# Exponentials behind the transpose for one of four attention batches

**Profiler page.** The page is one execution under the profiler, slowest core; times in us unless marked ns, Lnnn a source line. Parts: engine busy times, 40 slices in busy tenths (PEclk is TensorE's granted clock), DMA queues, the critical chain, the costliest instruction groups (busy, mean ns, idle before and its releaser), DMA issues.

```text
span 183.6 us, 4243 instructions; the slowest of 8 cores (183.2 to 183.6 us)
## 1 busy us (share of the span) xinstructions
PE 172.8 (94%) x1608; PEld 161.6 (88%) x1608; DVE 141.0 (77%) x382; ACT 114.8 (63%) x307; POOL 16.9 (9%) x30
## 2 busy tenths in 40 slices
PE   7799999999999999999999999999999999788970
PEld 7699999999999999999999899899989989566740
DVE  1497969445648589797885778689989999998993
ACT  3355756346735864349249679769479868899700
POOL 1000000000000001010000600010220200412122
PEclk9999999999999999999999999999999999999997
DMA  6895000841000000000000000000010000000012
GB/s 141 274 277 171 0 0 5 182 132 32 2 0 4 0 0 4 0 0 4 0 0 4 0 2 4 2 4 29 0 32 0 2 4 0 0 5 29 24 36 88
DMA packets 4820, 6.83 MB, mean 37 GB/s; under 512 B 576, under 2 KB 3392, under 8 KB 4800
## 3 DMA queue, kind: packets, MB, share of 16 engines
q1 hardware_dynamic: 4384, 6.04, 11.2%
q10 hardware_dynamic: 416, 0.52, 1.5%
HBM read 5.51 MB, written 1.05 MB: 36 GB/s over the span
## 4 chain that ended last, share of the span: by engine, by line
PE 86%; DMA 4%; DVE 4%; issue 2%; ACT 1%; POOL 1%; POOLq 0%; SPq 0%; DVEq 0%
PE gate_bank L410 64%; PE gate_bank L611 6%; PE gate_bank L636 4%; PE gate_bank L600 4%; DMA stage<-adjT 4%; PE gate_bank L527 3%; PE gate_bank L658 1%; PE gate_bank L545 1%; DVE r_tanh L1009 1%; PE gate_bank L620 1%; POOL rstd L1113 1%; ACT r_tanh L784 1%; DVE move L1023 0%; DVE x L1053 0%; ACT adjT_hi L693 0%
## 5 line engine op out<-in xcount | busy, mean ns | idle before, releaser
L410 PE MATMUL gate_bank<-aT_parts,w_hi 128*128 128x256 f32 x288 | 50.6, 284 | 0.0
L410 PEld LDWEIGHTS gate_bank<-aT_parts,w_hi 128*128 128x128 f32 x288 | 40.7, 189 | 0.6 <-ACT r_tanh L707 0.4
L410 PE MATMUL gate_bank<-aT_parts,w_lo 128*128 128x256 f32 x144 | 28.4, 280 | 0.0
L410 PEld LDWEIGHTS gate_bank<-aT_parts,w_lo 128*128 128x128 f32 x144 | 21.9, 188 | 0.0
L784 ACT ACTIVATE r_tanh<-r_tanh,stat 128x256 f32<-128x256 f32 x32 | 16.1, 505 | 4.9 <-DVE stat L1009 4.7
L707 ACT ACTIVATE r_tanh<-gate_bank,bias_r 128x256 f32<-128x256 f32 x24 | 10.1, 472 | 12.6 <-PE gate_bank L410 12.5
L410 PE MATMUL gate_bank<-rhT_parts,u_hi 128*128 128x256 f32 x96 | 17.4, 283 | 0.0
L784 ACT ACTIVATE z_tanh<-z_tanh,stat 128x256 f32<-128x256 f32 x32 | 15.9, 503 | 0.0
L1009 DVE CUSTOM_DVE_ANT_0 r_tanh<-gate_bank,mask 128x256 f32<-128x256 f32 x32 | 12.4, 417 | 3.7 <-PE gate_bank L600 3.7
L410 PEld LDWEIGHTS gate_bank<-rhT_parts,u_hi 128*128 128x128 f32 x96 | 13.8, 188 | 0.0
L707 ACT ACTIVATE gate_bank<-gate_bank,bias_v 128x256 f32<-128x256 f32 x24 | 9.7, 444 | 6.1 <-PE gate_bank L410 5.8
(11 more groups left out here) (152 smaller groups left out, 452.6 us busy)
## 6 DMA issues: line engine op xcount, KB each, us to landing
out<-x SPq DMA_DIRECT2D x8, 128.0 KB, 2.0
x<-x SPq DMA_DIRECT2D x3, 256.0 KB, 9.6
spare_a<-w4T SPq DMA_DIRECT2D x1, 512.0 KB, 7.4
spare_b<-w3T SPq DMA_DIRECT2D x1, 512.0 KB, 8.7
spare_a<-w5T SPq DMA_DIRECT2D x1, 512.0 KB, 9.5
hT<-xT SPq DMA_DIRECT2D x2, 256.0 KB, 9.5
spare_b<-u3T ACTq DMA_DIRECT2D x1, 256.0 KB, 2.6
x<-x ACTq DMA_DIRECT2D x1, 256.0 KB, 7.3
```

Source lines behind the costliest of these rows:

```text
L410: last = nc.tensor.matmul(psum, left_at(left[l], c), right_at(right[r], c), start=(start and n == 0), stop=(stop and n == wanted[-1]), ski ...
```

**Starting point.**

- median of 3 runs: 186.39 us (186.31 to 186.54)
- profiled execution's own time: 185.38 us
- its span, slowest core (all cores): 183.6 us (183.2 to 183.6)
- busy: TensorE, VectorE, ScalarE, GpSimd: 172.8, 141.0, 114.8, 16.9 us
- granted TensorE clock, mean per core: 0.994 to 0.999

**Task.**

```python
for _ in range(3):                       # gated graph network on x of 32 x 256 x 256
    a_in = a_out = adj @ h;  av = concat(a_in, a_out)
    z = sigmoid(lin(av, w3) + lin(h, u3));  r = sigmoid(lin(av, w4) + lin(h, u3))
    hv = tanh(lin(av, w5) + lin(r * h, u5))
    h = (1 - z) * h + z * hv
x = layernorm(x + h)
q, k, v = x @ Wq + bq, x @ Wk + bk, x @ Wv + bv          # 8 heads of 32
scores = q @ k.T / sqrt(32) + (1 - adj) * -1e9
out = softmax(scores) @ v
x = layernorm(x + out @ Wo + bo)
```

**Change tried.** For batch 2 the turned scores go through the exponential, where for the others the exponentials are turned. GpSimd subtracts the row's extremum from the masked scores (`shift`, `shift2`), `turn` transposes the differences, ScalarE's `copy` takes the exponential on the way out of PSUM (all eight heads on ScalarE, four before), and the sums come from a product of the turned exponentials with ones (`tot`), inverted over all 256 columns on VectorE (`inv`). For batch 2 `exp`, `exp2`, `rcp`, `fan`, `tri` and `spread` fall away. The lists of all engines are put in a new order, for the other batches too; the lists' ends and the parts with batch 2 are shown.

```diff
-COPIER = ("AVAVAVAA", "AVAVAVAA", "AVAVAVAV", "AVAVAVVV")
+COPIER = ("AVAVAVAA", "AVAVAVAA", "AAAAAAAA", "AVAVAVVV")
+TURNED_FIRST = (2,)
 TENSOR_ORDER
-    x1:30 o:10 o:11 ol:10 ol:11 q:30 k:30 vv:30 turn:20 turn:21 turn:22 score:30 tri:20 turn:23 mix:20
-    turn:30 turn:31 score:21 turn:32 turn:33 tri:30 mix:30 turn:24 score:31 turn:25 turn:26 turn:27
-    tri:21 turn:34 mix:21 turn:35 o:20 turn:36 ol:20 turn:37 ol:21 tri:31 mix:31 o:30 ol:30 ol:31
+    ol:10 ol:11 turn:20 q:30 k:30 turn:21 vv:30 turn:22 turn:23 score:30 tot:20 mix:20 turn:30 score:21
+    turn:31 turn:32 turn:24 turn:33 turn:25 tri:30 mix:30 turn:26 turn:27 score:31 tot:21 mix:21 turn:34
+    o:20 turn:35 turn:36 ol:20 turn:37 ol:21 tri:31 mix:31 o:30 ol:30 ol:31
 SCALAR_ORDER
-    exp2:16 k_hi:20 exp:17 exp2:17 copy:14 copy:16 q_hi:20 copy:17 spread:11 oT_hi:11 x1T_hi:30 exp:20
-    exp2:20 exp:21 exp2:21 exp:22 q_hi:30 k_hi:30 exp2:22 exp:23 exp2:23 copy:20 copy:22 spread:20
-    exp:30 exp2:30 exp:31 exp2:31 exp:32 exp2:32 copy:30 exp:33 exp2:33 exp:24 exp2:24 copy:32 exp:25
-    spread:30 exp2:25 exp:26 exp2:26 exp:27 exp2:27 copy:24 exp:34 exp2:34 copy:26 exp:35 exp2:35 exp:36
-    spread:21 exp2:36 exp:37 exp2:37 copy:34 spread:31
+    x1T_hi:30 q_hi:30 k_hi:30 copy:20 copy:21 copy:22 copy:23 exp:30 exp2:30 exp:31 exp2:31 exp:32
+    exp2:32 copy:30 exp:33 exp2:33 copy:32 copy:24 spread:30 copy:25 copy:26 copy:27 exp:34 exp2:34
+    exp:35 exp2:35 exp:36 exp2:36 exp:37 exp2:37 copy:34 spread:31
 VECTOR_ORDER
-    mask:22 mask2:22 stats2:10 mask:23 moments2:10 mask2:23 var2:10 q_lo:30 y2:11 k_lo:30 v:30 rcp:20
-    copy:21 stats2:11 mask:30 mask2:30 mask:31 copy:23 mask2:31 mask:32 mask2:32 moments2:11 var2:11
-    oT:20 mask:33 mask2:33 copy:31 mask:24 mask2:24 rcp:30 mask:25 copy:33 mask2:25 norm2:10 mask:26
-    mask2:26 oT:30 mask:27 mask2:27 mask:34 mask2:34 mask:35 rcp:21 copy:25 copy:27 mask2:35 mask:36
-    mask2:36 mask:37 mask2:37 copy:35 oT:21 norm2:11 copy:36 rcp:31 copy:37 y2:20 stats2:20 y2:21
+    mask2:22 y2:11 stats2:10 mask:23 q_lo:30 stats2:11 mask2:23 k_lo:30 v:30 moments2:10 var2:10
+    norm2:01 mask:30 mask2:30 mask:31 mask2:31 inv:20 mask:32 oT:20 moments2:11 mask2:32 var2:11 mask:33
+    mask2:33 mask:24 mask2:24 mask:25 mask2:25 mask:26 mask2:26 rcp:30 copy:31 copy:33 mask:27 mask2:27
+    norm2:10 oT:30 mask:34 mask2:34 mask:35 mask2:35 mask:36 inv:21 mask2:36 mask:37 norm2:11 oT:21
+    mask2:37 copy:35 rcp:31 copy:36 copy:37 y2:20 y2:21 stats2:20 moments2:20 var2:20 oT:31 stats2:21
 POOL_ORDER
-    fan:20 npow2:10 x1_bo:20 fan:30 npow2:11 fan:21 x1_bo:30 fan:31 npow2:20 npow2:21 npow2:30 npow2:31
+    x1_bo:20 shift:20 shift2:20 shift:21 shift2:21 shift:22 shift2:22 shift:23 shift2:23 x1_bo:30
+    npow2:10 npow2:11 shift:24 shift2:24 shift:25 shift2:25 fan:30 shift:26 shift2:26 shift:27 shift2:27
+    fan:31 npow2:20 npow2:21 npow2:30 npow2:31
 tensor
                 if name == "turn":
-                    pe.wait_ge(L.summed, at(HC, h * C + C - 1))
+                    if batch in TURNED_FIRST:
+                        pe.wait_ge(L.shifted, h * C + C)
+                    else:
+                        pe.wait_ge(L.summed, at(HC, h * C + C - 1))
+                if name == "tot":
+                    if h == 0:
+                        pe.wait_ge(ones_made, 1)
+                    for g in range(HEADS_PER_CHUNK):
+                        wait_copied(pe, L, slot, h * HEADS_PER_CHUNK + g)
+                    if h > 0:
+                        pe.wait_ge(L.oT_made, at(GROUPS, h - 1))
+                    for a in range(C):
+                        for g in range(HEADS_PER_CHUNK):
+                            last = nc.tensor.matmul(
+                                L.spread_bank[g * HEAD_DIM:(g + 1) * HEAD_DIM, 0:N], ones[:],
+                                L.probsT[h * HEADS_PER_CHUNK + g][:, a, :], start=(a == 0), stop=(a == C - 1))
+                    last.then_inc(L.totalled, 1)
 scalar
+            def behind_turn(to, turned_scores):
+                return nc.scalar.activation(to, turned_scores, ACT.Exp, scale=-1.0)
                 if name == "copy":
-                    copy_head(act, nc.scalar.copy, L, at, slot, h)
+                    copy_head(act, behind_turn if batch in TURNED_FIRST else nc.scalar.copy, L, at, slot, h)
 vector
-                if name == "oT":
+                if name == "inv":
+                    dve.wait_ge(L.totalled, h + 1)
+                    nc.vector.reciprocal(L.spread_sb[:, h, :],
+                                         L.spread_bank[:, 0:N]).then_inc(L.inverted, 1)
+                if name == "oT" and batch in TURNED_FIRST:
+                    dve.wait_ge(L.mixed, at(GROUPS, h))
+                    dve.wait_ge(L.inverted, h + 1)
+                    nc.vector.tensor_tensor(L.oT[:, h, :], L.mix_bank[:, 0:N],
+                                            L.spread_sb[:, h, :], ALU.mult).then_inc(L.oT_made, 1)
+                elif name == "oT":
 gpsimd
+                if name in ("shift", "shift2"):
+                    n = 0 if name == "shift" else 1
+                    pool.wait_ge(L.masked, at(HC, h * C + n))
+                    nc.gpsimd.tensor_scalar(L.probs(h)[:, n, :], L.probs(h)[:, n, :],
+                                            L.stat[slot % 2][:, n, 0, h:h + 1], None,
+                                            ALU.subtract).then_inc(L.shifted, 1)
```

More of the change, by code:

```diff
@@ L46 @@
 TENSOR_ORDER = in_order("""
[L47 to L56, removed]
@@ L57 @@
-    turn:11 al:121 turn:12 u:121 t:120 turn:13 ul:121 r:121 rl:121 tri:10 mix:10 z:121 score:11 x1:20
-    v:121 w:121 wl:121 k:20 turn:14 turn:15 turn:16 t:121 q:20 turn:17 vv:20 tri:11 mix:11 score:20
-    x1:30 o:10 o:11 ol:10 ol:11 q:30 k:30 vv:30 turn:20 turn:21 turn:22 score:30 tri:20 turn:23 mix:20
-    turn:30 turn:31 score:21 turn:32 turn:33 tri:30 mix:30 turn:24 score:31 turn:25 turn:26 turn:27
-    tri:21 turn:34 mix:21 turn:35 o:20 turn:36 ol:20 turn:37 ol:21 tri:31 mix:31 o:30 ol:30 ol:31
+    xt:0 warm:3 u:000 warm:1 ul:000 warm:1 a:000 xt:1 al:000 a:001 al:001 u:001 ul:001 r:000 rl:000 r:001 rl:001 z:000 a:100
@@ new lines @@
+    v:000 al:100 v:001 w:000 wl:000 z:001 w:001 u:100 t:000 wl:001 a:101 ul:100 v:100 u:101 a:010 r:100
+    al:010 rl:100 u:010 al:101 ul:010 t:001 u:011 r:010 ul:011 rl:010 a:011 ul:101 al:011 v:010 w:010
+    z:010 wl:010 r:011 r:101 rl:011 v:011 z:011 t:010 w:011 wl:011 rl:101 u:020 ul:020 a:020 al:020
+    t:011 z:100 r:020 rl:020 w:100 v:020 z:020 w:020 wl:020 wl:100 a:021 al:021 u:021 ul:021 r:021 t:020
+    rl:021 v:021 z:021 w:021 wl:021 v:101 x1:00 w:101 t:021 wl:101 z:101 k:00 q:00 x1:10 t:100 vv:00
@@ new lines @@
+    k:10 u:110 q:10 vv:10 t:101 u:111 score:00 a:110 a:111 al:110 turn:00 ul:110 turn:01 al:111 turn:02
+    ul:111 turn:03 r:110 tri:00 mix:00 rl:110 r:111 score:01 v:110 w:110 turn:04 wl:110 turn:05 z:110
+    rl:111 v:111 turn:06 turn:07 z:111 tri:01 mix:01 t:110 o:00 u:120 o:01 ol:00 a:120 ol:01 al:120
+    ul:120 score:10 w:111 wl:111 r:120 rl:120 v:120 z:120 t:111 w:120 wl:120 turn:10 turn:11 u:121 a:121
+    turn:12 al:121 turn:13 t:120 ul:121 tri:10 mix:10 r:121 score:11 rl:121 v:121 x1:20 z:121 w:121
@@ L62 @@
+    wl:121 turn:14 k:20 turn:15 turn:16 t:121 q:20 tri:11 turn:17 vv:20 mix:11 score:20 x1:30 o:10 o:11
+    ol:10 ol:11 turn:20 q:30 k:30 turn:21 vv:30 turn:22 turn:23 score:30 tot:20 mix:20 turn:30 score:21
+    turn:31 turn:32 turn:24 turn:33 turn:25 tri:30 mix:30 turn:26 turn:27 score:31 tot:21 mix:21 turn:34
+    o:20 turn:35 turn:36 ol:20 turn:37 ol:21 tri:31 mix:31 o:30 ol:30 ol:31
 """)
@@ L64 @@
     load:u3 load:x0.1
[L65 to L74, removed]
@@ L75 @@
-    copy:07 spread:01 cand:111 oT_hi:01 r_tanh:120 hT_hi:111 h_hi:111 rh_hi:120 exp:10 exp2:10 exp:11
-    z_tanh:120 exp2:11 exp:12 exp2:12 cand:120 exp:13 exp2:13 copy:10 a_hi:121 copy:12 r_tanh:121
-    spread:10 rh_hi:121 z_tanh:121 oT_hi:10 exp:14 x1T_hi:20 exp2:14 exp:15 exp2:15 cand:121 exp:16
-    exp2:16 k_hi:20 exp:17 exp2:17 copy:14 copy:16 q_hi:20 copy:17 spread:11 oT_hi:11 x1T_hi:30 exp:20
-    exp2:20 exp:21 exp2:21 exp:22 q_hi:30 k_hi:30 exp2:22 exp:23 exp2:23 copy:20 copy:22 spread:20
@@ L80 @@
-    exp:30 exp2:30 exp:31 exp2:31 exp:32 exp2:32 copy:30 exp:33 exp2:33 exp:24 exp2:24 copy:32 exp:25
-    spread:30 exp2:25 exp:26 exp2:26 exp:27 exp2:27 copy:24 exp:34 exp2:34 copy:26 exp:35 exp2:35 exp:36
-    spread:21 exp2:36 exp:37 exp2:37 copy:34 spread:31
+    x_hi:000 xT_hi:000 hi:adjT x_hi:001 xT_hi:001 hi:w4 a_hi:000 a_hi:001 hi:w3 r_tanh:000 x_hi:100
+    x_hi:101 hi:w5 xT_hi:100 r_tanh:001 hi:u5 rh_hi:000 xT_hi:101 rh_hi:001 z_tanh:000 cand:000
+    z_tanh:001 a_hi:100 hT_hi:000 cand:001 h_hi:000 r_tanh:100 hT_hi:001 a_hi:010 h_hi:001 hi:wq hi:wk
@@ new lines @@
+    r_tanh:010 rh_hi:010 a_hi:011 rh_hi:100 hi:wv a_hi:101 hi:wo z_tanh:010 cand:010 r_tanh:011
+    rh_hi:011 hT_hi:010 z_tanh:011 h_hi:010 cand:011 hT_hi:011 r_tanh:101 a_hi:020 z_tanh:100 r_tanh:020
```

(74 more changed lines are left out.)

**Outcome.** The kernel now needs 4.8% more time.

The changed kernel takes 194.93 us (194.21 to 196.22, six runs) against 186.35 us: 1.048 of the time before, 95% interval 1.0445 to 1.0516. That is 8.6 us more by the medians and 9.0 us by the ratio. The profiled execution took 194.21 us with a span of 192.3 us on the slowest core (183.6 before).

The account below looks back on a forecast made before the run. VectorE was taken to decide between 155 and 173.7 us: the last mask moves back some 2.5 to 3.5 us, about 1.5 us come back, about 1.3 us more in sum, giving 187.6 us, range 185.4 to 189.2.

Parts of the forecast that it names:

- The direction: Whole kernel: slower with chance 0.63, within 0.2% of the time before 0.12, faster 0.25.
- GpSimd would pace the masks: GpSimd's 16 subtractions, at its copy's 0.40 us each, take at least 6.4 us, 0.8 us a head, pacing beside the masks.
- The last mask on VectorE: End of VectorE's masks: with reciprocals, shifts and the later score:31, it moves back 2.5 to 3.5 us from 171.09 us.
- Only reordered, I count as nothing: TensorE's stages before 155 us: the new order there neither costs nor gains time.
- The reciprocals: VectorE's two 128x256 reciprocals for batch 2: about 2.0 us each, 4.0 us together, both standing in front of masks.
- a net load of 0.9 us: VectorE: sheds four copies and two small reciprocals, 3.1 us, gains two wide reciprocals, 4.0 us; load grows 0.9 us.
- What was to come back: After the last mask: about 1.5 us regained, without ScalarE's queue of exponentials and with oT:21 and norm2:11 already done.
- The strongest way to a faster time: Wide reciprocal at the product's 0.43 us, VectorE sheds 2.2 us, ScalarE's queue gone: 184.4 us; faster overall had chance 0.25.

**Why the prediction was wrong.**

The direction held: slower was forecast, at 187.6 us in a range up to 189.2, and slower it was, at 194.9 us. The size did not: 1.3 us more were forecast, and the main reason is the price of one instruction on GpSimd.

**The main cause was sized by the wrong instruction.** The prediction knew that GpSimd would pace the masks, but took its subtraction of 128x256 at the 0.40 us of its copy of that output shape, 0.8 us a head; it said "at least", yet neither the sum nor the range held more. It takes 0.93 us, 1.85 us a head. Behind score:21, the product for the scores of batch 2's second group of four heads, the eight subtractions of that group ran one behind the other for 7.3 us. TensorE's transposes waited for them, and score:31, the scores of batch 3's second group, began 8.5 us late. With a copy in place of each subtraction (and a constant scale of the exponential) the kernel took 1.0251 of the time before instead of 1.0481, and without any instruction there 1.0252. So the measured slowdown's largest part, 4.3 us of 9.0, is the price of that instruction, and the detour over a third engine cost nothing measurable at 0.42 us an instruction. The price reaches score:31 through the new list of TensorE, which has it behind all four of these transposes where it stood behind the first; whether an earlier place would have hidden it was not tried.

The Trainium skill's GPSIMD Engine Reference, section "Elementwise — side-by-side cycle accounting", puts the best case of a tight loop at about 1.8 cycles an element; by it 256 elements at the page's 1.2 GHz would be an estimate of 0.38 us beside the dispatch. The trace has 0.93 us with a per-partition scalar and 0.85 us with a constant, and the measurement decides.

By this the forecast's path went wrong too. The last mask on VectorE was to move back by 2.5 to 3.5 us from 171.09 us. Between the two profiled executions it moved back by 10.0 us (start us, length us):

```profile
181.11 0.42 DVE L1040 CUSTOM_DVE_ANT_0 z_tanh<-gate_bank,mask 128x256 f32<-128x256 f32 x1
```

**"Only reordered, I count as nothing" cost 1.7 us.** That was said of TensorE's stages before 155 us. The new order, in a part of GpSimd's list that the diff leaves out, put two of its additions of the output bias, each of two SBUF operands, beside operations of VectorE with two SBUF operands, at 77 and 125 us. Of those, one each time took 1.78 us in place of 0.69, and TensorE was 2.3 us behind by score:20, the first scores of batch 2; 1.6 us of that went with the two meetings. With the two additions together behind GpSimd's first widening of sums, as before, the ratio was 1.0389 instead of 1.0481. The Trainium skill says in SBUF — State Buffer, "SBUF: two separate sides", that GpSimd and a VectorE operation with two SBUF inputs take a shared pair of ports as an exclusive lock and the later one waits; the trace agrees, with 1.1 us of wait in front of a 0.69 us operation.

**The reciprocals were priced nearly right.** About 2.0 us was forecast for each of VectorE's two wide reciprocals, by the slope from a one-element operation to a reciprocal of 8; 1.76 us was measured. The sum set them against the copies that VectorE sheds, a net load of 0.9 us, and saw that they stand where others wait. They do: with copies of 0.42 us in their place the ratio was 1.0333 instead of 1.0481, so they cost 2.8 us, about twice the full difference of 1.34 us. That alone nearly fills the 2.5 to 3.5 us that were to hold the subtractions and the later score:31 as well.

**What was to come back came back in part.** Behind the last mask 1.5 us were to be regained, by ScalarE's shorter queue and by steps already done. From the start of that mask to the end of the span the changed kernel takes 11.5 us instead of 12.4 (medians over the cores), so 0.9 us came back; no run says by which of the two. ScalarE did fall from 17.39 to 11.05 us busy in the stretch from 155 to 173.7 us.

The strongest way to a faster time, 184.4 us, rested on a reciprocal at the price of a plain operation. With that made true, together with copies for the subtractions and the additions moved back, the kernel took 187.1 us, 1.0045 (1.0025 to 1.0064) of the time before. In its trace the stretches from score:30, the first scores of batch 3, to score:21 and from score:31 to the end are 1.4 us shorter each than before, and the others lose this again: 1.8 us from score:21 to score:31, 0.7 us each from score:20 to score:30 and on the way to score:20. The new order of the lists is the likely cause of the 1.8 us, by the chain of that trace; that is not shown by a run. So the direction was no luck as far as the reciprocals go, but they are the smaller part of the slowdown.

**What to carry to other kernels.**

Price an instruction by a row of the same engine and the same operation. Here a copy's row was less than half of what arithmetic of the same shape took on GpSimd; where the forecast stands or falls with such a term, the range must hold the case that it doubles. Relief on an engine pays only if the chain of waits runs through it; a cheap-looking hop to an idle engine can become the chain itself, above all when the next product stands behind the last of its instructions in a list. When a change comes with a new order of the lists, look for pairs of GpSimd and VectorE operations with two SBUF operands that now meet.

**What the runs showed of the hardware.**

- GpSimd, 128x256 in 32-bit floats: copy 0.40 us where it widens 8 columns to 256, 0.42 in place, tensor_scalar with a constant 0.85 us, with a per-partition scalar 0.93 us; the last stayed within 0.92 and 1.02 us in all 16 of the profiled execution.
- VectorE's reciprocal of 256 elements from PSUM took 1756 ns and one of 8 from SBUF 198 ns, 6.3 ns an element.
- TensorE's granted clock fell on the profiled core of the changed kernel (core 7), after ten microseconds in which it was 62% busy: the mean between 174.0 and 178.5 us was 0.62, a mix of the levels of 2.4 and 1.2 GHz, and score:31 took 1.5 us from its first matmul to the end of its last. In the same execution core 6 fell at the same place and cores 2 and 3 some microseconds earlier (a mean of 0.50 from 171 to 173 us), while cores 0, 1, 4 and 5 stayed at 1.00 with the same 62%. With the bias additions moved back the clock was 1.00 from 165 to 180 us on the profiled core, though TensorE was no busier before (6.21 us of the ten from 165 us in both), and score:31 took 1.0 us.

```profile
174.00:178.50 4.50, 4.38 (x52) 2.77 (x56) 2.11 (x11) 2.24 (x8) 0.07 (x1) 0.62 0.02 5
```
